# Relative-position attention: one context bank for three, and the second half of a query block run one block later

### What is the reference?

```python
B, S, D, H, R = (2, 2048, 1024, 16, 64)
idx = jnp.arange(s)
dist = jnp.clip(idx[None, :] - idx[:, None], -R, R) + R
pe_k = rel_emb_k[dist]
pe_v = rel_emb_v[dist]
...
score = jnp.einsum('bhqd,bhkd->bhqk', q, k) + jnp.einsum('bhqd,qkd->bhqk', q, pe_k)
attn = jax.nn.softmax(score, axis=-1)
ctx = jnp.einsum('bhqk,bhkd->bhqd', attn, v) + jnp.einsum('bhqk,qkd->bhqd', attn, pe_v)
```

### What was edited?

All products with the values go to one bank, in one matmul per tile of keys, and the bank alternates between query blocks. The sums of the clipped sides come from separate matmuls with a column of ones after the loop. The second half of the work on a query block (transposes back, embedding product, reciprocal, final product) is put into a function that is called after the next block's loop. The staging tiles move, all four loads of the band go to SyncE's queue, and ScalarE no longer waits for the band's stores. The new function and the core of the rest:

```diff
+    stA = [xb[4 + q][:, 1040:1424] for q in range(4)]
+    stB = [xb[4 + q][:, 1424:1936] for q in range(4)]
+    stC = [u1b[:, 3120:3632], u2b[:, 3120:3632], u3b[:, 3120:3632], x1bf[0:128, 694:1206]]
...
+    def b2_tail():
+        pd = st2["pend"]
+        if pd is None:
+            return
+        qbp, ctxp, rbcp, hp, parp, ern, fep = pd
+        p.wait("tensor", s_er[parp], ern)
+        p.wait("tensor", s_se, fep)
+        for qtl in range(4):
+            for ws in range(4):
+                p.op("tensor", lambda q, o=bchunk(qtl * 4 + ws),
+                     i_=stB[qtl][:, ws * 128:(ws + 1) * 128], idb=B["identb"]:
+                     q.matmul(o, i_, idb[:], is_transpose=True, start=True, stop=True),
+                     s_bt if (qtl == 3 and ws == 3) else None)
+        bt2 = p.sems["s_bt"].n
+        p.wait("scalar", s_bt, bt2)
+        for qtl in range(4):
+            p.op("scalar", lambda q, o=stC[qtl],
+                 i_=pchunk[qtl // 2][:, (qtl % 2) * 512:(qtl % 2 + 1) * 512]:
+                 q.activation(out=o, in_=i_, func=AF.Copy),
+                 s_se if qtl == 3 else None)
+        st2["be"] = p.sems["s_se"].n
+        p.op("scalar", lambda q: q.activation(out=sab[0:1, 0:512], in_=pb[0:1, 0:512], func=AF.Copy), None)
+        p.op("scalar", lambda q: q.activation(out=sab[0:1, 512:1024], in_=pb[0:1, 1536:2048], func=AF.Copy), s_se)
+        sat_tok = p.sems["s_se"].n
+        p.wait("tensor", s_se, st2["be"])
+        for qtl in range(4):
+            qtoff = qtl * 128
+            for ws in range(4):
+                p.op("tensor", lambda q, o=ctxp[0:64, qtoff:qtoff + 128], w=ws, s2=stC[qtl]:
+                     q.matmul(o, pvE[w], s2[:, w * 128:(w + 1) * 128], start=False, stop=False), None)
+        p.wait("tensor", s_se, sat_tok)
+        p.op("tensor", lambda q, o=ctxp: q.matmul(o[0:64, 0:512], pvb[0:1, 0:64], sab[0:1, 0:512], start=False, stop=False), None)
+        p.op("tensor", lambda q, o=ctxp: q.matmul(o[0:64, 0:512], pvb2[0:1, 0:64], sab[0:1, 512:1024], start=False, stop=False), None)
+        p.op("tensor", lambda q, o=ctxp: q.matmul(o[0:65, 0:512], zbuf[0:1, 0:65], MQS[0:1, 0:512], start=False, stop=True), s_ac)
+        a_close = p.sems["s_ac"].n
+        p.wait("vector", s_ac, a_close)
+        p.drain("vector")
+        p.op("vector", lambda q, c2=ctxp: q.reciprocal(out=srow[0:1, 0:512], in_=c2[64:65, 0:512]))
+        p.drain("vector")
+        rb_tok = p.op("vector", lambda q: q.tensor_copy(out=rbrow[:], in_=srow[0:1, 0:512]), s_ve)
+        p.wait("tensor", s_ve, rb_tok)
+        p.op("tensor", lambda q, o=rbcp: q.matmul(o, onesbr[0:1, 0:64], rbrow[:], start=True, stop=True), s_rbc)
+        rbc_tok = p.sems["s_rbc"].n
+        p.drain("vector")
+        p.op("vector", lambda q, c2=ctxp: q.tensor_copy(out=ccf[:, 0:512], in_=c2[0:64, 0:512]))
+        p.wait("vector", s_rbc, rbc_tok)
+        p.drain("vector")
+        st2["hb"] = p.op("vector", lambda q, hh=hp, b0=qbp * 512, r2=rbcp: q.tensor_tensor(
+            out=hb[hh // 2][64 * (hh % 2):64 * (hh % 2) + 64, b0:b0 + 512],
+            in0=ccf[:, 0:512], in1=r2, op=OP.mult), s_ve)
+        st2["ctxfree"][qbp % 2] = st2["hb"]
+        st2["pend"] = None
...
-            ctxA = pm[0:66, 1024:1536]
-            ctxB = pm[0:66, 1536:2048]
-            ctxC = pb[0:66, 0:512]
-            for ctx in (ctxA, ctxB, ctxC):
-                p.op("tensor", lambda q, o=ctx: q.matmul(o, zbuf[0:1, 0:66], MQS[0:1, 0:512], start=True, stop=False), None)
+            cbank = 1024 + 512 * (qb % 2)
+            ctxA = pm[0:66, cbank:cbank + 512]
+            rbcA = pm[64:128, cbank:cbank + 512]
...
                 p.wait("tensor", s_se, prev_exp_tok[pp])
+                p.op("tensor", lambda q, o=ctxA[0:65, 0:512], l=VE[kt][:, 65 * h:65 * h + 65],
+                     r=a_sl(kt, 0, 512), st=(kt == 0):
+                     q.matmul(o, l, r, start=st, stop=False), None)
+            b2_tail()
+            p.op("tensor", lambda q: q.matmul(pb[0:1, 0:512], zbuf[0:1, 0:1], MQS[0:1, 0:512],
+                                              start=True, stop=False), None)
+            p.op("tensor", lambda q: q.matmul(pb[0:1, 1536:2048], zbuf[0:1, 0:1], MQS[0:1, 0:512],
+                                              start=True, stop=False), None)
+            for kt in range(NTT):
+                k0 = 128 * kt
+                Ls = max(qb0, k0 + 192)
+                Rs = min(qb0 + 512, k0 - 64)
+                if Ls < qb0 + 512:
+                    p.op("tensor", lambda q, o=pb[0:1, Ls - qb0:512], r=a_sl(kt, Ls - qb0, 512):
+                         q.matmul(o, onesbc[:], r, start=False, stop=False), None)
                 if Rs > qb0:
-                    p.op("tensor", lambda q, o=ctxC[0:65, 0:Rs - qb0], l=VE[kt][:, 65 * h:65 * h + 65],
-                         r=a_sl(kt, 0, Rs - qb0):
-                         q.matmul(o, l, r, start=False, stop=False), s_tr)
-                if b0 < b1:
-                    p.op("tensor", lambda q, o=ctxA[0:65, b0 - qb0:b1 - qb0], l=VE[kt][:, 65 * h:65 * h + 65],
-                         r=a_sl(kt, b0 - qb0, b1 - qb0):
-                         q.matmul(o, l, r, start=False, stop=False), s_tr)
-                if Ls < qb0 + 512:
-                    p.op("tensor", lambda q, o=ctxB[0:65, Ls - qb0:512], l=VE[kt][:, 65 * h:65 * h + 65],
-                         r=a_sl(kt, Ls - qb0, 512):
-                         q.matmul(o, l, r, start=False, stop=False), s_tr)
-            p.op("tensor", lambda q, o=ctxB: q.matmul(o, zbuf[0:1, 0:66], MQS[0:1, 0:512], start=False, stop=True), None)
-            p.op("tensor", lambda q, o=ctxC: q.matmul(o, zbuf[0:1, 0:66], MQS[0:1, 0:512], start=False, stop=True), s_tr)
...
+                    p.op("tensor", lambda q, o=pb[0:1, 1536:1536 + Rs - qb0], r=a_sl(kt, 0, Rs - qb0):
+                         q.matmul(o, onesbc[:], r, start=False, stop=False), None)
+            p.op("tensor", lambda q: q.matmul(pb[0:1, 0:512], zbuf[0:1, 0:1], MQS[0:1, 0:512],
+                                              start=False, stop=True), None)
+            p.op("tensor", lambda q: q.matmul(pb[0:1, 1536:2048], zbuf[0:1, 0:1], MQS[0:1, 0:512],
+                                              start=False, stop=True), s_tr)
...
-            p.wait("scalar", s_ew[par], s_ew[par].n)
             for qtl in range(4):
                 qt = qb * 4 + qtl
-                p.dma("sync" if qtl % 2 == 0 else "scalar", stB[qtl],
-                      bass.AP(E2[par].tensor, 128 * qt * 640,
-                              [[641, 128], [1, 512]]), s_er[par])
...
+                p.dma("sync", stB[qtl], bass.AP(E2[par].tensor, 128 * qt * 640,
+                                                [[641, 128], [1, 512]]), s_er[par])
             er_need[par] = s_er[par].n
...
-            p.op("tensor", lambda q: q.nop(), None)
-            p.wait("tensor", s_ve, hb_tok)
+            st2["pend"] = (qb, ctxA, rbcA, h, par, s_er[par].n, fe)
...
+    b2_tail()
```

More of the change, by code:

```diff
@@ L557, in build_block2 @@
     s_qrg = [p.sem("s_qrg0"), p.sem("s_qrg1")]
+    s_bt = p.sem("s_bt")
+    s_ac = p.sem("s_ac")
+    s_rbc = p.sem("s_rbc")
+    s_bf = p.sem("s_bf")
     s_ew = [p.sem("s_ew0"), p.sem("s_ew1")]
@@ L914, in build_block2 @@
     prev_pe_done = 0
-    prev_be = 0
-    cc_prev = 0
     last_sc = 0
@@ L919, in build_block2, with bchunk @@
     last_skq_use = 0
-    last_a_consumed = 0
     prev_exp_tok = [0, 0]
     hb_tok = 0
+    stA = [xb[4 + q][:, 1040:1424] for q in range(4)]
+    stB = [xb[4 + q][:, 1424:1936] for q in range(4)]
+    stC = [u1b[:, 3120:3632], u2b[:, 3120:3632], u3b[:, 3120:3632], x1bf[0:128, 694:1206]]
+    pchunk = [pb[:, 512:1024].bitcast(BF16), pb[:, 1024:1536].bitcast(BF16)]
+    def bchunk(c):
+        return pchunk[c // 8][:, (c % 8) * 128:(c % 8 + 1) * 128]
+    st2 = {"pend": None, "be": 0, "hb": 0, "ctxfree": [0, 0]}
@@ L937, in build_block2 @@
         p.wait("scalar", s_tr, last_skq_use)
+        p.wait("tensor", s_se, p.sems["s_se"].n)
         qr_ev = [0, 0]
@@ L941, in build_block2 @@
             pp = qt % 2
-            bank = pb[:, pp * 512:(pp + 1) * 512]
+            bank = pb[:, 512 + pp * 512:1024 + pp * 512]
             if qr_ev[pp]:
@@ L973, in build_block2 @@
             qb0 = qb * 512
-            p.wait("tensor", s_qe[par], qe_tok)
-            ctxA = pm[0:66, 1024:1536]
-            ctxB = pm[0:66, 1536:2048]
-            ctxC = pb[0:66, 0:512]
-            for ctx in (ctxA, ctxB, ctxC):
-                p.op("tensor", lambda q, o=ctx: q.matmul(o, zbuf[0:1, 0:66], MQS[0:1, 0:512], start=True, stop=False), None)
+            cbank = 1024 + 512 * (qb % 2)
+            ctxA = pm[0:66, cbank:cbank + 512]
+            rbcA = pm[64:128, cbank:cbank + 512]
             tchunks = {}
@@ L1004, in build_block2 @@
             first_t = True
+            p.wait("tensor", s_qe[par], qe_tok)
+            if st2["ctxfree"][qb % 2]:
+                p.wait("tensor", s_ve, st2["ctxfree"][qb % 2])
```

(54 more changed lines are left out.)

### Where does the old version spend its time?

The page is one execution under the profiler, slowest core; times in us unless marked ns, Lnnn a source line. Parts: engine busy times, 40 slices in busy tenths (PEclk is TensorE's granted clock), DMA queues, the critical chain, the costliest instruction groups (busy, mean ns, idle before and its releaser), DMA issues.

```text
span 10809.1 us, 59401 instructions; the slowest of 8 cores (10584.2 to 10809.1 us)
## 1 busy us (share of the span) xinstructions
PE 5033.9 (47%) x18503; PEld 1978.5 (18%) x18503; DVE 2881.3 (27%) x4233; ACT 1720.6 (16%) x3073; POOL 839.8 (8%) x813
## 2 busy tenths in 40 slices
PE   4354454444444444444444444423346952344694
PEld 2111111111111111111111111111112410111241
DVE  5746321011111010101111103163333116333314
ACT  2100001222222222222222220101111010111100
POOL 0000000000000000000000000021110102111010
PEclk8676775555555555555555557655568975556896
DMA  3000220111110111111111011200002310000241
GB/s 55 9 4 0 51 36 29 37 31 37 33 34 26 32 34 37 32 37 32 36 33 34 26 32 39 55 0 0 1 5 24 35 24 0 1 0 5 24 35 62
DMA packets 458423, 285.21 MB, mean 26 GB/s; under 512 B 307482, under 2 KB 403995, under 8 KB 454027
## 3 DMA queue, kind: packets, MB, share of 16 engines
q0 software_dynamic: 222240, 81.89, 6.7%
q1 hardware_dynamic: 162156, 103.56, 3.6%
q10 hardware_dynamic: 73728, 95.98, 2.5%
HBM read 227.39 MB, written 118.96 MB: 32 GB/s over the span
## 4 chain that ended last, share of the span: by engine, by line
PE 40%; DVE 19%; DMA 18%; ACT 12%; issue 6%; SPq 2%; DVEq 1%; POOL 1%; ACTq 1%; POOLq 0%; PEldq 0%
DMA sc_amax<-amaxc 7%; ACT xb L1064 6%; DMA sc_qre<-wm 5%; PE pm L1908 3%; PE pb L1929 3%; PE pb L1070 3%; PE pm L1078 2%; SPq L49 2%; DVE wm L1179 2%; DMA xb<-sc_e 2%; PE pm L1047 2%; PE pm L1057 2%; PE pm L1430 2%; PE pb L1722 1%; PE pm L1974 1%
## 5 line engine op out<-in xcount | busy, mean ns | idle before, releaser
L1171 DVE COPY wm<-pm 1x512 f32<-1x512 f32 x64 | 43.8, 685 | 4176.9 <-PE pm L1167 4176.9
L1064 ACT ACTIVATE xb<-pm 128x512 bf16<-128x512 f32 x1024 | 611.6, 597 | 2062.8 <-PE pm L1057 1426.6
L49 POOL DMA_DIRECT2D wj<-sc_qre x128 | 70.5, 553 | 4694.0 <-DMA sc_qre<-wm 2039.0
L946 PE MATMUL pb<-wj 128*128 128x512 bf16 x256 | 147.2, 588 | 521.1 <-ACT wm L952 444.2
L1688 DVE TENSOR_REDUCE amaxc<-pm 128x1 f32<-128x640 f32 (+4 forms) x256 | 181.5, 739 | 763.8 <-PE pm L1684 762.7
L1136 PE MATMUL pb<-identb,xb 128*128 128x128 bf16 x1024 | 119.4, 310 | 539.7 <-DMA xb<-sc_e 539.7
L1078 PE MATMUL pm<-xb,U 128*65 128x512 bf16 (+2 forms) x448 | 245.3, 548 | 258.4 <-ACT xb L1064 258.4
L1733 ACT ACTIVATE xb<-pb 128x512 bf16<-128x512 f32 x448 | 244.6, 595 | 631.5 <-PE pb L1722 630.9
L1057 PE MATMUL pm<-wj 128*128 128x512 bf16 (+4 forms) x576 | 308.6, 536 | 0.0
L1047 PE MATMUL pm<-qer,wj 128*128 128x512 bf16 (+4 forms) x576 | 307.4, 534 | 0.0
L1710 PE MATMUL pb<-wm,zbuf 1*65 1x512 bf16 x64 | 38.6, 603 | 522.1 <-DMA wj<-sc_amax 522.1
(11 more groups left out here) (445 smaller groups left out, 9706.8 us busy)
## 6 DMA issues: line engine op xcount, KB each, us to landing
sc_qre<-wm ACTq DMA_DIRECT2D x256, 256.0 KB, 2.0
wm<-l1f_w POOLq DMA_DIRECT2D x116, 256.0 KB, 5.1
sc_xspill<-xr SPq DMA_DIRECT2D x16, 1024.0 KB, 13.4
xb<-sc_e SPq DMA_DIRECT2D x128, 128.0 KB, 2.8
xb<-sc_e ACTq DMA_DIRECT2D x128, 128.0 KB, 2.8
wm<-W_qkv POOLq DMA_DIRECT2D x48, 256.0 KB, 4.2
sc_e<-xb ACTq DMA_DIRECT2D x112, 96.0 KB, 2.0
sc_e<-xb SPq DMA_DIRECT2D x112, 96.0 KB, 1.9
```

The source lines that it names most:

```text
L49: self.on(eng, lambda q, o=out, i=in_, s=sem: q.dma_start(out=o, in_=i).then_inc(s.h, 16))
L1064: q.activation(out=o, in_=i_, func=AF.Exp), s_se)
```

### How fast was the old version?

| | us |
|---|---|
| time, median of 2 runs (10712.74 to 10817.54) | 10765.14 |
| the profiled execution | 10810.6 |
| its span, on the slowest core (core 5) | 10809.1 |
| PE busy (share of the span) | 5033.9 (47%) |
| DVE busy | 2881.3 (27%) |
| ACT busy | 1720.6 (16%) |
| POOL busy | 839.8 (8%) |
| mean granted TensorE clock of that core, as a share of full speed | 0.616 |

### What was predicted before the run?

Latency of a serial ring was taken as the bound. Terms summed to 6.0 us a turn, 390 us over 64 turns, plus 1 to 2 us a head: 10,360 us, 8 times in 10 between 10,200 and 10,540.

### What happened to the run time?

Run time went down by 3.6%.

| | before | after |
|---|---|---|
| median time, us | 10812.47 (10 runs, 10712.74 to 10834.85) | 10422.51 (11 runs, 10354.60 to 10560.32) |
| ratio, 95% interval | | 0.9643 (0.9609 to 0.9676) |

The kernel became 390 us faster (10812.47 - 10422.51). A run in the chip's slower state, in which the cores of a die show a lower granted clock and take longer (10560.32 here), counts in the medians and ranges of this document and not in the ratios. The sums of the page of the kernel after, slowest core (core 4): busy time by engine, then the granted clock in 40 slices, in tenths of full speed.

A forecast was written before the change was run, and what follows sets the result against it.

The forecast's parts named there:

- a ring in which engines wait for one another: Attention: one serial ring, 62.44 us a turn, 16 heads by 4 query blocks, bound by latency, no engine full.
- the largest term: Band's round trip through memory, 3949.67 to 3955.65: 5.98 us a turn leave the path, covered by the next block's loop.
- the deferral (5.98 + 0.8): Round trip of the band, 5.98 us, plus 0.8 us from the 4.12 us ahead of it, of which about 3.3 stay.
- the rest (1.3 + 2.27 + 3.89 - 8.2): Per turn: fewer loop matmuls 1.3 us, row-sum adding 2.27, final adds, product and opening matmuls 3.89, less added sums 8.2.
- The shorter VectorE chain: Leaving the path each turn: adding up three row sums, 2.27 us, and final adds, product and opening matmuls, 3.89 us.
- What was to stay: Tail of a turn: back transposes, copies and products, 7.76 us, and reciprocal, cast and broadcast, 4.74 us, remain.
- The price of the sums: Added per turn: 14 widths of 512 columns in some 18 matmuls and four zero matmuls, 0.43 us a width, 8.2 us.
- The counter-case: Sums unpipelined at some 0.63 us each, 14 us a turn; band loads 2 us late; turn 1.5 us longer, about 10,860 us.
- The turn into the next head: VectorE's head copies, now behind TensorE's sums, were to give 1 to 2 us a head more.

### Why was the prediction right?

**The main cause was named.** The prediction took the kernel for a ring in which engines wait for one another, and the largest term for the store and reload of the band weights (5.98 us a turn), which the second half of a block's work (the tail), run one block later, would hide behind the next loop. With the tail put back in place and all else of the change kept, the kernel took 10862.92 us, ratio 1.0044 to the kernel before, and TensorE stood idle for 8.42 us at that point of the turn. With the tail one block later it took 10422.51 us, ratio 0.9643. The deferral is the whole gain. The other half of the change, one bank in place of three, is what makes room for it: it takes work from VectorE and adds about as much to TensorE, and without the deferral the attention took 4702.9 us against 4714.1 before. The forecast has the same shape: of its 6.0 us a turn the deferral (5.98 + 0.8) is 6.8 and the rest (1.3 + 2.27 + 3.89 - 8.2) is -0.7. Read from one plain turn of each kernel, the deferral gave 7.1 us (61.51 with the tail in place to 54.38) and the rest 0.9 (62.44 before to 61.51).

**The shorter VectorE chain came as forecast.** Adding up three row sums (2.27 us) and the final adds, product and opening matmuls (3.89 us) left TensorE's path. What was to stay did: the tail up to the reciprocal is 7.60 us against 7.76, reciprocal to broadcast 4.59 against 4.74.

**The price of the sums was set too high.** The prediction took 14 widths of 512 columns and four zero matmuls at 0.43 us a width, 8.2 us. The stage took 6.63 us, because TensorE's granted clock rose from 0.50 to full speed while it ran, so that its last matmul took 0.22 us a width. That the sums lie on the path was right: with the 18 matmuls left out the kernel took 10153.75 us, 269 us less. The counter-case, in which each sum would have taken some 0.63 us and all of them 14 us a turn, did not come.

**Two costs were missed, and the cheaper sums paid for them.** A plain turn gained 8.1 us (62.44 to 54.38) where 6.0 were forecast; three quarters of that difference is the sums. But turns into a second block gained only 4.0 us (62.4 to 58.4). The prediction had the cause in its counter-case, loads queued behind the moved transfers and 2 us late in every turn, and left it out of its sum; TensorE waited 4.5 us for them, in one turn out of four. With the loads put first in the queue those waits, 71.4 us on the profiled core, were gone. The turn into the next head, from which 1 to 2 us more than a plain turn's gain was expected, gained 4.9 us, 1 us less than the 6.0 forecast for a plain turn. The part that was forecast came, with the cheaper sums in it: from the last exponential of a head to ScalarE's first copy of the next head's query-times-embedding products the time fell by 7.6 us (31.7 to 24.1, medians over the heads). But the stores of these products lie on the path behind it, and there the 16 copies with their stores took 2.4 us longer (40.3 to 42.7) and the loads up to the first exponential 0.9 us (9.0 to 9.9). The deferred transfers run at the same time as the second of the stores. In the chain of the kernel after, the first row here is that store, and the last a usual one:

```profile
4158.20 3.73 DMA sc_qre<-wm
...
4162.69 2.06 DMA sc_qre<-wm
```

From issue to landing the second store of a head took 3.3 us, against 2.0 in the kernel before (medians over the heads). With the tail put back in place, where the reloads of the band have landed before these stores begin, it took 2.0 us again. So sharing the time with the deferred transfers costs 1.3 us a head. Why the other stores and the loads behind them take some 2 us longer is open.

That the sum came out so near is in part luck. The two plain turns of a head gained about 2 us more than was forecast, and the other two turns 2 to 3 us less.

**The range.** 10,360 us was forecast and 10422.51 measured. The forecast stood on a gain of about 405 us from what was then the median of two runs, 10765.14; ten runs of the same kernel gave 10812.47, and the gain was 390. Of the 62 us between forecast and result 47 are that shift of the start.

### What carries over to other kernels?

In a ring of engines that wait for each other, look for the stretch in which TensorE waits for memory, and put the work that needs the answer one iteration later; what it costs is buffers, and freeing them may cost compute on the very engine that gains, here 269 us of sums on TensorE. Then go through every queue that the deferred transfers share with others: a wait at the head of SyncE's queue delayed loads that had nothing to do with it, and the cure was to issue those loads earlier. Add up extra matmuls at the rate of the row that follows another matmul, since the price of an isolated one, here 0.6 us, would have made the 22 added here look like 13 us.

### What did the hardware show that was not expected?

**The clock rises once a turn.** In the kernel before, the granted clock of TensorE is 0.50 of full speed, 1.2 GHz, over the whole attention. In the kernel after it goes to 1.0, 2.4 GHz, in each turn. The busy times by stretch show it in both kernels (us; busy us of PE, PEld, DVE, ACT and POOL with the number of instructions; granted clock, DMA share, GB/s); first the kernel before over its attention:

```profile
1753.00:6500.00 4747.00, 2001.42 (x7209) 802.28 (x7209) 530.33 (x557) 1095.41 (x1969) 155.58 (x290) 0.50 0.11 33
```

then the kernel after, the end of a tail, the sums and what follows:

```profile
3977.00:3979.00 2.00, 2.00 (x8) 0.53 (x9) 1.29 (x2) 0.00 (x0) 0.00 (x0) 0.50 0.00 0
3979.00:3981.00 2.00, 2.00 (x9) 0.69 (x7) 0.00 (x0) 0.00 (x0) 0.00 (x0) 0.50 0.03 8
3981.00:3983.00 2.00, 2.00 (x10) 0.71 (x9) 0.00 (x0) 0.00 (x0) 0.00 (x0) 0.97 0.00 0
3983.00:3985.00 2.00, 1.41 (x14) 0.67 (x12) 0.00 (x0) 0.65 (x3) 0.00 (x0) 1.00 0.00 0
3985.00:3988.00 3.00, 0.31 (x2) 0.20 (x2) 0.00 (x0) 1.48 (x4) 0.00 (x0) 0.99 0.38 118
3988.00:3992.00 4.00, 2.12 (x5) 0.36 (x3) 0.00 (x0) 1.19 (x2) 0.00 (x0) 0.50 0.54 117
```

TensorE ran without a pause from the matmul that spreads the reciprocal on, the clock rose while the sums ran, and it fell again behind a stretch in which TensorE waited 3.27 us for the first exponential. In a turn of its chain of waits 12 transposes take 0.79 us, a matmul of 512 columns behind another 0.22 us, and the first product of the next loop 0.38 us. In the chain of the kernel before, at the lower clock, these took 1.41, 0.43 and 0.61 us:

```profile
3945.55 0.43 PE pb L1080
3945.98 1.41 PE pb L1099 x12
...
3975.74 0.61 PE pm L1078
```

With the 18 sums left out the clock stays at 0.50, so it is the sums that raise it, and they give back about 1 us a turn of their price behind them. The Trainium skill, "TensorE: Matmul & The Clock Gate", section "Part 1: The HAM clock gate (the "warmup" mystery)", says that the clock has two states, half and full, that half is the default, and that activity of the array releases it. The trace agrees: 0.50 over 4747 us of the kernel before, 1.00 behind the sums.

**A wait in a queue holds what stands behind it.** Five loads whose data had long been ready (GpSimd's half of the same block's loads was issued from 3943.86 on) were issued only after SyncE had waited for another transfer and issued four more, from 3990.61 on, and cost 4.5 us a head. The Trainium skill, "DMA: Bandwidth & Descriptors", section "Anatomy of one DMA — SWDGE (gpsimd) path", says, there of the transfers that GpSimd issues, that the DMA engines themselves do not wait on semaphores; the wait is made by the engine that issues, ahead of the dispatch. The trace shows the same for SyncE's queue: it issued nothing from the store at 3986.00 until 3988.72, when the stores of the band weights had landed (3988.65), and with these loads put ahead of the stores the 71.4 us of waits went.
